# Norms and experts in shared blocks, and a first granule picked by a product, in an eight-layer graph and expert network

**Profile.** How to read it: one execution, slowest core, us unless ns; L and a number is a source line. 1 busy time by engine, 2 the same in 40 slices (tenths; PEclk the granted TensorE clock), 3 DMA queues, 4 the chain that set the end, 5 groups by cost and what they waited for, 6 DMA issues and landing times. The chain is left out here.

```text
span 2386.3 us, 28543 instructions
## 1 busy us (share of the span) xinstructions
PE 1992.9 (84%) x9076; PEld 1039.4 (44%) x9112; DVE 989.6 (41%) x2936; ACT 489.1 (20%) x1236; POOL 344.2 (14%) x363
## 2 busy tenths in 40 slices
PE   8798967999579698869886859869779999949995
PEld 4354545777233233323332323324334444438883
DVE  6463533000367786778677830136420111121111
ACT  0152521111213350125012402217110000010000
POOL 0000001333146204520462000000000000010002
PEclk9899988999789799879987979989889999969997
DMA  0202048994465206520556059943360220078892
GB/s 25 80 1 89 1 184 302 329 326 162 106 194 158 73 1 208 143 75 1 150 149 204 12 202 387 387 140 140 108 219 0 75 75 0 0 288 308 310 333 86
DMA packets 181873, 359.79 MB, mean 151 GB/s; under 512 B 29008, under 2 KB 38496, under 8 KB 181728
## 3 DMA queue, kind: packets, MB, share of 16 engines
q1 hardware_dynamic: 156992, 283.54, 33.4%
q0 software_dynamic: 24736, 74.34, 10.7%
HBM read 335.22 MB, written 22.62 MB: 150 GB/s over the span
## 5 line engine op out<-in xcount | busy, mean ns | idle before, releaser
L1257 POOL DMA_INDIRECT w<-xl_d,src_i x228 | 231.4, 1015 | 414.9 <-DMA xl_d<-XL 263.1
L926 PEld LDWEIGHTS ps<-tokT,w 128*128 128x128 f32 x2304 | 263.8, 194 | 11.4 <-issue 6.7
L926 PE MATMUL ps<-tokT,w 128*128 128x128 f32 x2304 | 264.6, 278 | 3.5 <-DVE tokT L1017 3.5
L1370 PE MATMUL ps<-w,oht 128*128 x660 | 199.9, 406 | 49.6 <-issue 44.9
L1461 ACT ACTIVATE w<-ps 128x512 f32<-128x512 f32 x114 | 65.6, 596 | 375.5 <-PE ps L1375 120.4
L1370 PEld LDWEIGHTS ps<-w,oht 128*128 128x128 bf16 x684 | 61.1, 101 | 185.5 <-issue 163.2
L1375 PE MATMUL ps<-w,ident 128*128 128x512 f32 x228 | 128.9, 646 | 7.2 <-issue 7.2
L1070 POOL DMA_INDIRECT spread_d<-N,slot x12 | 11.8, 984 | 769.0 <-DVE slot L998 766.0
L940 PE MATMUL ps<-w,O 128*128 128x512 f32 x256 | 111.2, 592 | 0.0
L1598 DVE SCALAR_TENSOR_TENSOR w<-w,att 128x512 f32<-128x512 f32 x114 | 77.8, 682 | 64.8 <-issue 32.9
L1621 DVE SCALAR_TENSOR_TENSOR M<-pen,L,M 128x128 bf16 x228 | 78.2, 343 | 41.7 <-issue 35.4
(11 more groups left out here) (444 smaller groups left out, 3057.6 us busy)
## 6 DMA issues: line engine op xcount, KB each, us to landing
w<-L_ffn_W SPq DMA_DIRECT2D x16, 2048.0 KB, 13.2
w<-L_ffn_W SPq DMA_DIRECT2D x8, 4096.0 KB
w<-fc1T SPq DMA_DIRECT2D x32, 1024.0 KB, 14.3
w<-fc2T SPq DMA_DIRECT2D x32, 1024.0 KB, 14.3
w<-L_ffn_w_gate SPq DMA_DIRECT2D x20, 1024.0 KB, 10.6
w<-L_ffn_w_up SPq DMA_DIRECT2D x20, 1024.0 KB, 13.6
w<-L_ffn_w_down SPq DMA_DIRECT2D x10, 2048.0 KB
w<-L_ffn_w SPq DMA_DIRECT2D x8, 2048.0 KB, 12.6
```

The lines of the kernel that those rows point to most:

```text
L926: m = pe.matmul(k.ps[:, 1 + (q * ins + i) % 4, s * P:(s + 1) * P], self.W1[u][i][:, f, (q * T + s) * P:(q * T + s + 1) * P], self.tokT[:, ...
L1257: gp.indirect_dma_start(self.G[:, i % FAR_AHEAD, :], None, k.xl_d, bass.IndirectOffsetOnAxis(ap=k.src_i[:, i:i + 1].bitcast(U32), axis=0)) ...
L1370: m = pe.matmul(bank, self.oht[:, i * P:(i + 1) * P], self.XP[:, q].rearrange("p t n -> p (t n)")[:, bass.ds(at, D)], start=False, stop=(q ...
```

**Timings so far.**

- time, median of 3 runs: 2386.29 us (2381.55 to 2393.45)
- profiled execution: its own time / span: 2388.08 us / 2386.3 us
- mean granted TensorE clock: 0.915 of full speed
- PE busy: 1992.9 us (84%)
- DVE busy: 989.6 us (41%)
- ACT busy: 489.1 us (20%)
- DMA moved: 359.79 MB, mean 151 GB/s

**Task.**

```python
# layer 2 (h is a normalised attention output): one of 8 experts a token, by argmax
idx = jnp.argmax(softmax(h @ gate_W + gate_b)); hid = gelu(h @ W1[e] + b1[e]); out = (hid @ W2[e] + b2[e]) * gw
# layer 4: experts by position, tok = x_attn.reshape(2, 8, 32, 512); every expert gets 64 tokens
normed = (xf - mu) / jnp.sqrt(var + 1e-05) * ln_g + ln_b          # a second norm inside the layer
x_attn = normed @ attn_w.T + attn_b + xf
h = gelu(einsum("meti,ehi->meth", tok, fc1_w) + fc1_b); y = einsum("meth,edh->metd", h, fc2_w) + fc2_b
out = gelu(yf @ next_w.T + next_b)
# layer 7: four two-step graph experts, the two best of a gate are added
h = relu(aggr(h) @ Wl[e, l] + bl[e, l] + h @ Wr[e, l])
# layer 8: two of 8 experts a token
y = (silu(flat @ w_gate[e]) * (flat @ w_up[e])) @ w_down[e]
```

**Modification.**

`Norm` is `layernorm` as an object whose parts of each engine run in the block of the stage behind it, with semaphores of its own; layers 2, 7 and 8 use it. In the routed layers the tokens of granule 0 no longer come back from DRAM: VectorE writes a 0/1 matrix `place` of the tokens that have slots 0 to 127, and TensorE multiplies the normed rows by it, which gives the granule already turned. The wait for the scattered rows moves to granule 1. In layer 7 the product over neighbours comes ahead of the gate. Layer 4 becomes one block: the second norm's gain is put on by column at the eviction, the loads of the last product's weights come ahead of the experts, the turning of hidden values is interleaved with the first product, and two of the last product's four row tiles are made inside the last pair.

```diff
+    def vector(self, v):
+        k, x, rows, mv, rstd, gain = self.k, self.x, self.rows, self.mv, self.rstd, self.gain
+        ch = Chain(v, k.dve_step)
+        for t in range(T):
+            last = v.bn_stats(self.st[:, t, :], x[:, t, :])
...
+        for t in range(T):
+            steps[-1](t).then_inc(self.normed.sem, 1)
+        for f in (1, 3):
+            v.wait_ge(self.turned.sem, self.turned.at(f + 1))
+            v.tensor_copy(self.cols[:, f, :], k.ps[:, f, :]).then_inc(self.cols_v.sem, 1)
...
+    def tensor(self, pe):
+        k = self.k
+        keep_busy(pe, k, 7, 9)
+        for t in range(T):
+            pe.wait_ge(self.normed.sem, self.normed.at(t + 1))
+            for f in range(T):
+                m = pe.transpose(k.ps[:, f, t * P:(t + 1) * P], self.rows[:, t, f * P:(f + 1) * P], k.ident[:])
+                if t == T - 1:
+                    m.then_inc(self.turned.sem, 1)
...
+        self.place = self.W2[1][:, 0, :].rearrange("p (t n) -> p t n", t=T)
+        self.first_places, = signals(c, k, "first_places")
...
-        for g in range(self.granules):
+        for g in range(1, self.granules):
...
             u = g % 2
+            if g == 1:
+                sp.wait_ge(k.owned.sem, k.owned.at(1))
+                sp.wait_ge(k.ffn_sent.sem, k.ffn_sent.at(16 * T * self.r.choices))
             if g:
                 e = sp.value_load(self.own_i[0:1, g:g + 1], min_val=0, max_val=EXPERTS - 1)
             if g >= 2:
                 sp.wait_ge(k.ffn_hidden.sem, k.ffn_hidden.at(self.quads * (g - 1)))
-            if g == 0:
-                sp.wait_ge(k.ffn_sent.sem, k.ffn_sent.at(16 * T * self.r.choices))
-            sp.dma_start(self.tok[u][:], self.spread[g * P:(g + 1) * P, :]).then_inc(k.ffn_tok[u].sem, 16)
             if g:
+                sp.dma_start(self.tok[u][:], self.spread[g * P:(g + 1) * P, :]).then_inc(k.ffn_tok[u].sem, 16)
                 self.first_weights(sp, g, e)
                 if g >= 2:
                     sp.wait_ge(k.ffn_y.sem, k.ffn_y.at(g - 1))
+                else:
+                    sp.wait_ge(k.ffn_turned.sem, k.ffn_turned.at(1))
                 self.second_weights(sp, g, e)
...
+        self.norm.tensor(pe)
+        self.norm.wait_cols(pe)
         self.r.tensor(pe)
...
             u = g % 2
-            pe.wait_ge(k.ffn_tok[u].sem, k.ffn_tok[u].at(16 * (g // 2 + 1)))
             if g == 0:
-                pe.wait_ge(k.owned.sem, k.owned.at(1))
-            for f in range(T):
-                m = pe.transpose(k.ps[:, 0, f * P:(f + 1) * P], self.tok[u][:, f * P:(f + 1) * P], k.ident[:])
+                pe.wait_ge(self.first_places.sem, self.first_places.at(1))
+                for f in range(T):
+                    for t in range(T):
+                        m = pe.matmul(k.ps[:, 0, f * P:(f + 1) * P], self.rows[:, t, f * P:(f + 1) * P],
+                                      self.place[:, t, :], start=(t == 0), stop=(t == T - 1))
+            else:
+                pe.wait_ge(k.ffn_tok[u].sem, k.ffn_tok[u].at(16 * (g // 2 + u)))
+                for f in range(T):
+                    m = pe.transpose(k.ps[:, 0, f * P:(f + 1) * P], self.tok[u][:, f * P:(f + 1) * P], k.ident[:])
             m.then_inc(k.ffn_turned.sem, 1)
...
+        for t in range(T):
+            last = v.tensor_scalar(self.place[:, t, :], k.ramp_f[:, 0:P], self.slot_f[:, t, 0:1], None, ALU.is_equal)
+        if choices == 2:
+            ch.link(last)
+            for t in range(T):
+                last = v.scalar_tensor_tensor(self.place[:, t, :], k.ramp_f[:, 0:P], self.slot_f[:, t, 1:2],
+                                              self.place[:, t, :], ALU.is_equal, ALU.add)
+        last.then_inc(self.first_places.sem, 1)
...
+                for j, m in enumerate(("pos_g", "pos_b")):
+                    sp.dma_start(gc[:, j, :], i_[m]).then_inc(k.loaded.sem, 16)
...
+                sp.wait_ge(mixed.sem, mixed.at(T))
+                sp.dma_start(W[:], rows_of(i_["next_wT"])).then_inc(k.loaded.sem, 16)
+                for j in range(1, PAIRS):
+                    for q in range(T):
+                        sp.wait_ge(hid.sem, hid.at(T * (j - 1) + q + 1))
+                        x.load_first(sp, j, q)
+                    if j == PAIRS - 1:
+                        sp.wait_ge(biased.sem, biased.at(j))
+                        sp.dma_start(nb, bcast(i_["L1_ffn_next_b"])).then_inc(k.loaded.sem, 16)
+                    for q in range(T):
+                        sp.wait_ge(summed.sem, summed.at(T * (j - 1) + q + 1))
+                        x.load_second(sp, j, q)
...
+                keep_busy(pe, k, 7, 9)
+                for g in range(2):
+                    for t in range(T):
+                        pe.wait_ge(normed.sem, normed.at(T * g + t + 1))
+                        for f in range(T):
+                            m = pe.transpose(k.ps[:, T * g + f, t * P:(t + 1) * P], rows[g][:, t, f * P:(f + 1) * P],
+                                             k.ident[:])
+                            if t == T - 1:
+                                m.then_inc(turned.sem, 1)
+                pe.wait_ge(k.loaded.sem, k.loaded.at(80))
+                for t in range(T):
+                    if t == 0:
+                        pe.wait_ge(cols_a.sem, cols_a.at(T))
+                    for f in range(T):
+                        if t == 0:
+                            here = (cols_a, cols_v)[f % 2]
+                            pe.wait_ge(here.sem, here.at((T if f % 2 == 0 else 0) + f // 2 + 1))
+                        m = pe.matmul(k.ps[:, t, :], W[:, f, t * P:(t + 1) * P], N2T[:, f, :], start=(f == 0),
+                                      stop=(f == T - 1))
+                    m.then_inc(mixed.sem, 1)
...
+                for j in range(PAIRS):
+                    for q in range(T):
+                        first(j, q)
+                        if q:
+                            turn_hidden(j, q - 1)
+                        elif j:
+                            turn_y(j - 1)
+                        if j == PAIRS - 1 and q in (1, 2):
+                            if q == 1:
+                                pe.wait_ge(k.loaded.sem, k.loaded.at(96))
+                            last(q - 1, 2 * (q - 1), 7)
+                    turn_hidden(j, T - 1)
+                    if j:
+                        pe.wait_ge(y_out.sem, y_out.at(j))
+                    for s in range(HT):
+                        if s % T == 0:
+                            pe.wait_ge(gelued.sem, gelued.at(T * j + s // T + 1))
+                            for u in range(2):
+                                pe.wait_ge(k.pos_second[u][s // T].sem, k.pos_second[u][s // T].at(16 * (j + 1)))
+                        for u in range(2):
+                            m = pe.matmul(k.ps[u * SL:(u + 1) * SL, 6, :], hT[:, s, u * SL:(u + 1) * SL],
+                                          W2[u][:, s, :], start=(s == 0), stop=(s == HT - 1))
+                        if s % T == T - 1:
+                            m.then_inc(summed.sem, 1)
+                turn_y(PAIRS - 1)
+                last(2, 1, 7)
+                last(3, 3, 0)
...
-        layernorm(k, k.X, k.N, k.NT, early=loads)
-        with nc.Block() as block:
-            @block.tensor
-            def _(pe):
-                r.tensor(pe, 4)
-                mm_cols(pe, k, 0, k.N, k.Cn).then_inc(k.mm.sem, 1)
-
-            @block.scalar
-            def _(a):
...
+        norm = Norm(k, c, k.X, k.N, k.NT)
...
+                norm.tensor(pe)
+                for t in range(T):
+                    for f in range(T):
+                        m = pe.matmul(k.ps[:, T + t, :], k.N[:, f, t * P:(t + 1) * P], k.Cn[:, f, :], start=(f == 0),
+                                      stop=(f == T - 1))
+                    m.then_inc(neighbors.sem, 1)
+                norm.wait_cols(pe)
+                r.tensor(pe, 3)
+
...
-                    layernorm(k, O, k.N, k.NT, gain=gb, early=ffn.early, gain_loaded=k.gain_loaded)
-                    done((k.gain_loaded, 32))
```

More of the change, by code:

```diff
@@ L468, in layernorm, with __init__, scalar, wait_cols @@
         done((k.ready, 1), (k.copied, 1), (k.mm, T), (k.tp, T))
+class Norm:
+    def __init__(self, k, c, x, rows, cols, gain=None, gain_loaded=None):
+        self.k, self.x, self.rows, self.cols, self.gain, self.gain_loaded = k, x, rows, cols, gain, gain_loaded
+        self.stats, self.root, self.normed, self.turned, self.cols_v, self.cols_a = signals(
+            c, k, "norm_stats", "norm_root", "normed_rows", "norm_turned", "norm_cols_v", "norm_cols_a")
+        self.st, self.mv, self.rstd = sb(c, k, "stats", [P, T, 6]), sb(c, k, "mv", [P, T, 2]), sb(c, k, "rstd", [P, T])
+    def vector(self, v):
[5 more added lines that the diff above has]
+        for t in range(T):
+            last = v.bn_aggr(mv[:, t, :], self.st[:, t, :])
+        last.then_inc(self.stats.sem, 1)
+        v.wait_ge(self.root.sem, self.root.at(1))
```

(189 more changed lines are left out.)

220 lines of the change are left out of this document (62 added, 158 removed).

**Predicted.** TensorE was taken to bound the kernel where the change acts, idle at the seams, with DMA bounding layer 4's experts. Gains of 31, 17 and 32 us sum to 80 us, or 2306; with 5 us given back, 2311 us, between 2295 and 2336.

**Outcome.** Faster: a run takes 3.8% less time than it did.

The changed kernel takes 2296.95 us (median of 4 runs, 2290.56 to 2303.12). Against the kernel before, in the same sessions (2386.64 us), the ratio is 0.9615, with a 95% interval of 0.9587 to 0.9644: 92 us less, on 2386.29 us some 2294 us. The four runs lie near 2291 and near 2303 us, two each, and the runs do not show why; the profiled execution, at 2290.56 us, is one of the faster two, so its span is 97 us shorter and not 92.

What follows compares the result with a forecast made beforehand.

Steps and rivals of the forecast that it cites:

- The waits of the gates for the norm's block: Gates of layers 2, 7 and 8: 32.0 us of waits go in a shared block, all but about 1 us each.
- one more seam in layer 7: Layer 7: one more seam of about 2 us goes, within the 31 us for the gates' waits.
- The first granule's tokens by a product: Layers 2 and 8: small VectorE operations, products and one eviction replace rows through DRAM, about 6 and 7 us, saving 17 us.
- the product taking 4.1 us: Layers 2 and 8: sixteen float32 products count as 32 instructions at 0.129 us, or 4.1 us.
- 25 us of earlier start: Layer 4: experts start 25 us earlier, without the 14.42 us seam and some 10 us of gain passes, eviction waits and seams.
- 10 us of hidden tail: Layer 4: half of the last product of 13.97 us, and its seam, hide in the weight stream: 10 us.
- 3 us lost to the loads moved ahead: Layer 4: the last weights, now ahead of the experts' weight stream, cost it 1 MB or 3 us.
- a stretch that DMA bounds: Layer 4's experts: DMA bounds them (share 0.98, 362 GB/s), so the stream of weights only moves forward.
- 5 us are given back: Whole kernel: 5 us taken off the gain for weights that TensorE now reaches before they land.

**Why the prediction was right in direction and short in size.**

The forecast was 2311 us, between 2295 and 2336. The median of 2296.95 us lies just inside, but by the ratio against the kernel before (0.9615, so 2294 us) the gain is just past the range's end. The main cause of the measured outcome is the one that was forecast, the end of TensorE's waits: those at the seams between a norm and its stage, the first granule's way through DRAM, and layer 4's late start and tail. Each was shown by putting it back alone into the changed kernel: 34 us for the norms in blocks of their own, 22 us for the granule through DRAM, 33 us for layer 4, each within about 12 us. The step that failed is a term that the forecast put at nothing without a reason: it took every product behind a wait at its old length. With the waits gone TensorE's clock was granted higher behind them, and the same products took 14 us less.

- *The waits of the gates for the norm's block go, with one more seam in layer 7: 31 us.* Right. The waits ahead of the gates fell from 32.0 to 1.9 us, layer 7's product over neighbours filling the third, and its second seam of 2.4 us went too: 32.5 us by the rows.
- *The first granule's tokens by a product save 17 us, the product taking 4.1 us.* Too high for the step from the kernel before to the changed one. From the slots to the first expert product layer 2 went from 12.66 to 8.11 us and layer 8 from 17.43 to 9.07 us: 12.9 us. The term that was mis-sized is the product: 6.10 and 5.75 us. The 0.129 us an instruction came from a stretch at a granted clock of 0.88, and the product ran at 0.61 and 0.65, behind 7 us of tiny products and VectorE steps. Still, in a shared block the product is worth more than it showed, 22 us when it is taken out: the trip through DRAM would then run against the loads of the first weights (waits of 36.1 us, where the kernel before had 29.4).
- *Layer 4: 25 us of earlier start, 10 us of hidden tail, 3 us lost to the loads moved ahead, in a stretch that DMA bounds: 32 us.* The start was right: the first expert product came 27.8 us after the start of the norm in place of 52.9, which is 25.0 us. Behind it the sum was right by luck, 6.6 us (159.6 in place of 166.1) where 7 were forecast. In the kernel before DMA did not bound the first three of the four pairs of experts, which took 34.1, 34.5 and 34.3 us; TensorE waited only 5.7 us for weights, all in the fourth. In the changed kernel the first two pairs together took 61.9 us in place of 68.6, which the forecast did not count: TensorE's waits when it turns the hidden values, 5.0 us of it, went with the interleaving (10.0 us over the four pairs before, 0.8 after; no run takes the interleaving alone away). The third pair took 40.6 us in place of 34.3, waiting for weights. The fourth, which now holds half of the last product, took 43.2 us in place of 42.1, and what lies behind it fell by 7.2 us, from 21.1 to 13.9. So DMA bounded only the fourth pair before, and in the changed kernel it bounds the experts from the third pair on: with half of the weights' bytes left out of all pairs but the first, layer 4 fell by 13 us.
- *5 us are given back for weights that TensorE reaches before they land.* This did not come in the routed layers: no wait of the first expert products on their weights shows in layers 2 and 8. In layer 4 it did come: the waits for weights rose from 5.7 to about 11 us. They are within its 31.6 us, where the shorter turning made up for them.
- *What was left out: the clock.* The forecast took every product at its old length. In the kernel before the clock was granted at 0.50, 1.2 GHz, over the gates, behind seams in which TensorE had idled for 9 to 12 us, and over the first expert product it had not yet come back to 1.00 (0.88). With the idle time gone the gates of layers 2, 7 and 8 took 4.63, 3.63 and 4.55 us in place of 6.97, 6.96 and 6.97, the first expert products 14.56 us in place of 16.50 and 16.62, and the neighbours' product 13.90 in place of 15.43: 14 us by the rows. That it is the clock and not the loads then in flight is shown for two of the gates by the kernel before with its seams kept: spare products in them alone brought the gates of layers 2 and 8 to 3.71 and 3.95 us, with DMA as busy as ever, and the kernel to 0.9965 of its time. For layer 7 the two traces show it: its gate fell to 3.63 us with the same DMA share of 1.04, and its neighbours' product got shorter with more DMA beside it (1.04 in place of 0.09). For the first expert products (4 us) it is read from the granted clock alone; DMA beside them was a little less busy too (0.81 in place of 1.02 in layer 2). The Trainium skill, "TensorE: Matmul & The Clock Gate", section "What's actually happening", says that a monitor of recent activity switches the array between 1.2 and 2.4 GHz, slow after idling and fast under load; the traces agree for layers 2 and 8, with 0.50 over the gates behind idle seams and 1.00 and 0.91 behind busy ones. Behind layer 7's busy seam the clock fell to 0.68 over the gate, which took 5.21 us; why stays open.

So the sum as it came is 32.5 + 12.9 + 31.6 + 14, or 91 us, where 75 was forecast: 4 us too much on the product, 14 us of clock not counted, 5 us given back that layer 4's own sum already bore, and 1 us of the rest.

**What to carry to other kernels.**

A wait that ends with a block, while the engines named have long been done, is worth its full length only if nothing else needs that time; look at what the block's last arrival does (here it was only issuing loads), and then count also what the engine does behind the wait, at the clock that it had there and at the one it would have without the wait. When several waits on one path go together, each is worth more or less than alone: the way through DRAM became dearer once the seams were gone (waits of 36.1 us in place of 29.4), with the DMA queues busy beside it where they had been half idle. And when a stage is started earlier, look for the stream that has no slack left: here it was the weights of layer 4, and with half of their bytes left out of three of its four pairs the layer took 13 us less.

**What the runs showed of the hardware.**

- Over the gates behind seams in which TensorE idled for 9 to 12 us its granted clock was 0.50, and they took up to twice as long: the 32 instructions of layer 2's gate took 6.97 us at 0.50 and 3.71 us at 1.00. Spare products in the seams shortened the gates when there were more of them and they ended nearer: layer 2's took 6.97 us with 40 of them that ended 4.57 us ahead and 3.71 us with 58 that ended 0.30 us ahead; layer 8's 5.25 us with 28 (3.31 us ahead) and 3.95 us with 40 (1.35 us ahead).
- Over layer 7's gate the mean granted clock was 0.68, and the gate took 5.21 us, even with 12.3 us of spare products right ahead of it; in the changed kernel, right behind the product over neighbours, it was 1.00.
- TensorE's wait for the indirect stores of 4 and 8 tiles and the reading back of a granule was 3.2 and 3.5 us longer in a shared block, where weight loads filled the DMA queues (waits of 15.47 and 20.59 us against 12.25 and 17.14 us, DMA share 0.96 against 0.42 and 0.46); that the loads are the cause is not shown.
